# Scores of the two small attentions multiplied in two halves of two row quarters each

### What is the reference?

```python
def attention(q, k, v, mask):
    scores = jnp.einsum('bhqd,bhkd->bhqk', q, k) / jnp.sqrt(jnp.float32(HD))   # HD = 16, 16 heads
    scores = scores * mask - 10000.0 * (1.0 - mask)
    probs = jax.nn.softmax(scores, axis=-1)
    return jnp.einsum('bhqk,bhkd->bhqd', probs, v)
...
ctx = merge_heads(attention(split_heads(q), split_heads(k), split_heads(v), ltor_mask))
x = hidden_states + ctx @ w_ao + b_ao
...
ctx = merge_heads(attention(split_heads(q), split_heads(k), split_heads(v), cross_mask))
x = x + ctx @ w_co + b_co
...
return x + gelu(ln_out @ w1 + b1) @ w2 + b2
```

### Which lines change?

The loops over the score matmuls are reordered. All matmuls of quarters 0 and 1 (every sample b, both t) come first, then all of quarters 2 and 3. Within a half the order is sample, then t, then the two quarters. Each quarter's signal still hangs on its last matmul, so the signals of quarters 0 and 1 now stand in the middle of the stage. Operands, destinations and number of matmuls are the same, and no other engine's program changes.

```diff
                 keys = (kbd, kbd2)[a][g]
-                for p in range(PAIRS):
-                    for t in range(CT):
-                        for b2 in range(2):
-                            b = 2 * p + b2
-                            for r4 in range(4):
-                                r = slice(32 * r4, 32 * r4 + 32)
-                                last = mm(R[g][r4][L * b2:L * b2 + L, p * C + t * P:p * C + (t + 1) * P], qT[g][r, t, b * L:(b + 1) * L],
+                for half in range(2):
+                    for b in range(G):
+                        for t in range(CT):
+                            for r4 in (2 * half, 2 * half + 1):
+                                r, b2 = slice(32 * r4, 32 * r4 + 32), b % 2
+                                last = mm(R[g][r4][L * b2:L * b2 + L, b // 2 * C + t * P:b // 2 * C + (t + 1) * P], qT[g][r, t, b * L:(b + 1) * L],
                                           keys[r, t, :, b * L:(b + 1) * L], start=True, stop=True)
-                                if (p, t, b2) == (PAIRS - 1, CT - 1, 1):
+                                if (b, t) == (G - 1, CT - 1):
                                     last.then_inc(on(g, "s_p"), 1)
```

### What did one profiled run look like?

One profiled execution on the slowest core, in us unless ns is written; L12 is line 12 of the kernel. 1 busy time (PEld: TensorE's weight loads), 2 busy tenths in 40 slices (PEclk: granted clock), 3 DMA queues, 4 the chain that ended last, 5 costly groups with the idle time before them and its releaser, 6 DMA issues.

```text
span 349.3 us, 6455 instructions; the slowest of 8 cores (344.3 to 349.3 us)
## 1 busy us (share of the span) xinstructions
PE 304.7 (87%) x2430; PEld 223.1 (64%) x2430; DVE 218.4 (63%) x489; ACT 179.6 (51%) x488; POOL 123.0 (35%) x128
## 2 busy tenths in 40 slices
PE   2698999999799999999986999976798679797893
PEld 2575676676447777755554678835576557586781
DVE  1456655643756368989765559998758975484103
ACT  2059788877567566636932344426134444363342
POOL 6035644554353734242430430051027711450200
PEclk9999999999999999999998999996999989999998
DMA  8998920000000000000000000000000000000001
GB/s 174 280 286 221 339 65 3 1 2 0 2 0 2 2 2 0 2 0 3 0 3 0 0 2 0 2 2 0 3 0 2 3 0 2 2 0 2 0 0 63
DMA packets 6511, 12.82 MB, mean 37 GB/s; under 512 B 3408, under 2 KB 5584, under 8 KB 5968
## 3 DMA queue, kind: packets, MB, share of 16 engines
q1 hardware_dynamic: 6192, 11.96, 12.2%
q10 hardware_dynamic: 288, 0.44, 0.5%
HBM read 11.87 MB, written 0.52 MB: 35 GB/s over the span
## 4 chain that ended last, share of the span: by engine, by line
PE 66%; DVE 16%; ACT 7%; issue 6%; DMA 2%; SPq 1%; POOL 1%; DVEq 0%; ACTq 0%; POOLq 0%
PE psum L476 10%; PE psum L499 9%; PE psum L517 8%; PE psum L534 6%; PE psum L540 5%; PE psum L788 4%; PE psum L795 3%; PE psum L642 3%; ACT p L883 3%; DVE av L1350 2%; PE psum L470 2%; PE psum L482 2%; DMA fold_w<-in_wts_dram 2%; PE psum L757 2%; PE psum L528 1%
## 5 line engine op out<-in xcount | busy, mean ns | idle before, releaser
L1086 POOL TENSOR_TENSOR p<-p,rs 128x512 f32<-128x512 f32 x64 | 66.5, 1059 | 89.3 <-DVE rs L1250 89.3
L883 ACT ACTIVATE p<-psum,nm 128x256 f32<-128x256 f32 x128 | 59.2, 478 | 21.2 <-DVE nm L1242 16.3
L1242 DVE TENSOR_REDUCE nm<-psum 128x2 f32<-128x512 f32 x64 | 41.7, 679 | 27.8 <-PE psum L476 27.5
L499 PE MATMUL psum<-wts,p 128*128 128x128 f32 x256 | 39.0, 285 | 2.1 <-ACT pt L840 2.1
L499 PEld LDWEIGHTS psum<-wts,p 128*128 128x128 f32 x256 | 28.7, 144 | 16.9 <-issue 12.5
L476 PE MATMUL psum<-c_n,q 64*128 64x256 f32 x128 | 38.1, 424 | 1.2 <-ACT q L865 0.9
L476 PE MATMUL psum<-c_w,q 64*128 64x256 f32 x128 | 37.9, 423 | 0.6 <-ACT p L883 0.5
L840 ACT ACTIVATE pt<-psum 128x512 f32<-128x512 f32 x48 | 28.1, 602 | 19.3 <-PE psum L499 19.2
L517 PE MATMUL psum<-pt,v 128*64 128x256 f32 x256 | 31.6, 386 | 0.0
L476 PEld LDWEIGHTS psum<-c_n,q 64*128 64x128 f32 x128 | 23.2, 199 | 6.3 <-ACT q L865 2.2
L883 ACT ACTIVATION_READ_ACCUMULATOR p<-psum,nm 128x1 f32 x128 | 26.8, 210 | 0.0
(11 more groups left out here) (202 smaller groups left out, 604.9 us busy)
## 6 DMA issues: line engine op xcount, KB each, us to landing
wts<-in_wts_dram SPq DMA_DIRECT2D x1, 3072.0 KB, 19.0
wts<-in_wts_dram SPq DMA_DIRECT2D x1, 2240.0 KB, 16.4
wts<-in_wts_dram SPq DMA_DIRECT2D x1, 1664.0 KB, 8.6
wts<-in_wts_dram SPq DMA_DIRECT2D x1, 1536.0 KB, 10.4
x_n<-in_x_dram SPq DMA_DIRECT2D x4, 128.0 KB, 5.2
c_n<-in_ctx_dram SPq DMA_DIRECT2D x4, 128.0 KB, 4.7
c_w<-in_ctx_dram SPq DMA_DIRECT2D x4, 128.0 KB, 4.9
out_dram<-xh SPq DMA_DIRECT2D x2, 256.0 KB, 2.2
```

Of the source, the lines that this page charges most:

```text
L499: last = tr(turn_bank(i)[:, kt * C + qt * P:kt * C + (qt + 1) * P], p0[:, i % 4, qt, kt * P:(kt + 1) * P], ident)
L883: last = A(p0[:, i % 4, qt, :], use_banks(u)[e][:, qt * C:(qt + 1) * C], ACT.Exp, bias=nm0[:, i % 8, qt:qt + 1], accum_out=rs0[:, i % 8, q ...
L1086: GT(p, p, rs0[:, i % 8].unsqueeze(2).to_broadcast([P, 2, C]), ALU.mult).then_inc(l0_div, 1)
L1242: V.tensor_reduce(nm0[:, i % 8, :], two(use_banks(u)[e]), AX, ALU.max, negate=True).then_inc(l0_max, 1)
```

### How fast was the old version?

| what | value |
|---|---|
| time, median of 3 runs | 352.64 us (349.84 to 357.07) |
| the profiled execution's own time | 351.08 us |
| its span on the slowest core | 349.3 us (cores 344.3 to 349.3) |
| TensorE matmul busy | 304.7 us, 87% |
| VectorE busy | 218.4 us, 63% |
| ScalarE busy | 179.6 us, 51% |
| GpSimd busy | 123.0 us, 35% |
| chain that ended last | PE 66%, DVE 16%, ACT 7%, issue 6% |

### What was predicted before the run?

It took the chain through the score stages, on VectorE or TensorE, as the bound: three stages add nothing, the fourth 0.85 us on TensorE before the MLP, giving 353.5 us, range 350.5 to 356.8 us.

### Faster or slower?

About level: a run takes 0.29% more time than it did.

The changed kernel takes 351.77 us (median of 21 runs), the kernel before 350.92 us (median of 21, the first three among them). The ratio is 1.0029, with a 95% interval of 1.0016 to 1.0042: 0.29% slower, 1.02 us (350.92 x 0.0029), with 0.56 to 1.47 us as the interval. Runs in which one die ran at a lower clock are in the medians and left out of the ratio.

What follows compares the result with a forecast made beforehand.

Steps and rivals of the forecast that it cites:

- nearly all eight tiles were in use and the change leaves four: Score stage: 64 records at 0.108 us stream 6.9 us in 1.2 us, nearly filling eight tiles; the change leaves four at a time.
- the first half comes out after about 1.15 us, as before, and the early release is worth nothing: Score stage: a half takes 0.86 us plus 0.3 us start and drain; first quarters released after 1.15 us, last after 2.0.
- TensorE is held 0.85 us longer each time: Every score stage: the last two quarters are released after 2.0 us, so TensorE is held 0.85 us longer.
- the first two stages lose nothing, as VectorE or something else ends last there: First two score stages: VectorE or something else ends last, so the longer TensorE stage adds nothing.
- the third stage loses nothing and the fourth all of its delay: Third stage: chain goes to VectorE, nothing lost; fourth: the other group's MLP stands right behind the scores and gets 0.85 us.
- The sum: Whole kernel: only the fourth score stage pays, +0.85 us, giving 353.5 us.
- The ways to another time: Whole kernel: 351.7 us if record issue is the limit, 357 us if only two tiles run at a time.
- issue at 0.015 us a record: Score stages: a half is out after 0.7 us, two chain stages start masks 0.5 us earlier each; 351.7 us.
- only two tiles run at a time: Score stages: each stage grows by 2.2 us and the time is 357 us.

### Why the change cost 1.0 us, and where the prediction was right and wrong

**The main cause.** The change makes each of the four score stages 0.58 us longer on TensorE (1.21 to 1.79 us) without releasing the first two row quarters any earlier, and in two of the four stages, the first and the last, other TensorE work of the path stands right behind the scores. In the last stage that is the MLP of the other group, and the whole 0.59 us is still there at the sums with the values of the last attention (22.72 to 23.31 us after the stage's start on all eight cores). From there to the end the quickest cores take 24.1 us in both kernels and the slowest 24.6, so nothing of it is won back. In the first stage it is L652, the matmuls that sum the RWKV outputs of the other group, and 0.30 us of the delay is left at L703, a matmul of the RWKV layer's group norm (9.80 to 10.10 us after the stage's start). With the halves in the first and last stage alone both ways grew by the same amounts and the ratio was 1.0025 (1.0000 to 1.0051); with the halves in the other two alone neither grew and it was 1.0005 (0.9985 to 1.0026).

**That nearly all eight tiles were in use and the change leaves four was right.** A tile is here a part of TensorE of 32 rows by 64 output columns. Before, a stage streams 64 records of 0.109 us in 1.21 us. With four tiles, whether row quarters or column halves, it takes 1.62 us; with two tiles 2.59 us. The page of the Trainium skill TensorEngine Tiling (Array Packing), section Tiling Modes, lists eight tiles for 32 rows by 64 columns and says that tiles work independently; the three lengths, 1.21, 1.62 and 2.59 us, agree.

**That the first half comes out after about 1.15 us, as before, and the early release is worth nothing, was right.** The first mask starts after 1.18 us in the third stage and 1.26 in the fourth, in both kernels. A quarter has eight records on each of its two tiles whatever is done beside it, 0.87 us plus start and drain. Even with one quarter at a time the fourth stage's first mask started only after 1.21 us. The late half was in time, as forecast: the four masks of the fourth stage run through in 2.49 us, 2.48 before. Against a common signal at the end of the longer stage the early one is worth 0.8 us, but that only makes good what the order would cost.

**That TensorE is held 0.85 us longer each time was too large: 0.58 us measured.** The term put the whole second half after the first. The runs show them overlapping: with the two column halves alternating inside a half, the second half's records start at 0.51 us while the first half has until 0.87, and the stage took 1.62 us, so four tiles cost 0.41 us. Another 0.17 us comes from taking t inside the sample, which keeps four matmuls in a row on the two tiles of one column half; alternating the column halves took the stage from 1.79 to 1.62 us.

The page TensorE: Matmul & The Clock Gate of the Trainium skill, section The mechanism, says that matmuls start strictly in program order. The trace with alternating column halves differs: by the rhythm of the starts, records of the second half start at 0.513 us, ahead of records of the first half at 0.596 us and later, and 44 records have started by the one that carries the first half's last signal, though the half has only 32. The measurement decides.

**That the first two stages lose nothing, as VectorE or something else ends last there, failed in the first stage.** In the kernel before, VectorE does run there almost without a gap; the step did not ask who feeds VectorE next. The add of the RWKV outputs on VectorE waits for L652, which stands behind the scores on TensorE. VectorE was busy until just before that add and covered part of the delay; it then waited 0.29 us, and 0.30 us was left at L703 on all eight cores. For the second stage the step was right: with the halves in it, second to third stage stayed at 10.9 us.

**That the third stage loses nothing and the fourth all of its delay was right**, at 0.01 and 0.59 us.

**The sum.** Forecast +0.85 us from one stage; measured 0.59 + 0.30 = 0.89 us from two, and 1.02 us (0.56 to 1.47) by the times. That 0.85 and 0.89 lie so near is luck, two errors that cancel: a term 0.27 us too large and a stage left out, which gives 0.30 us at L703. The forecast of 353.5 us also stood on a median of three runs, 352.64, one of them at 357.07; with 21 runs it is 350.92, so 353.5 us is 2.6 us above the kernel before and not 0.85. Of the distance to the measured time, 353.5 less 351.77, 1.7 of 1.73 us come from that base.

**The ways to another time** did not come about. Had issue at 0.015 us a record set the pace, a half would have been out after 0.7 us and the masks would have started earlier; the third stage's first mask started after 1.18 us as before. Had only two tiles run at a time, a stage was to grow by 2.2 us; the changed order uses four. That price was too large as well: with two tiles at a time, one quarter after another, the stage took 2.59 us, 1.38 us more than before, as the quarters overlap too. And its 357 us put the 2.2 us on two stages, where the forecast let only one pay.

**What stays open.** What the delay of 0.30 us at L703 is worth at the end isn't shown: behind it lies a stretch at the lower clock whose length differs from core to core. The start of the first stage to the start of the second was 31.91 to 33.31 us before and 32.08 to 32.37 us after; the shortest grew by 0.17 us, and the mean of the eight cores did not grow (32.26 and 32.21 us). Two cores of the kernel before show the stretch (columns: the stretch, its length, then PE, PEld, DVE, ACT and POOL busy us with the number of instructions, PEclk, DMA share, GB/s), core 0 and then core 3:

```profile
239.90:243.90 4.00, 4.00 (x24) 3.69 (x21) 3.90 (x8) 1.36 (x4) 0.00 (x0) 0.57 0.00 0
243.90:261.81 17.91, 14.60 (x126) 11.76 (x124) 12.28 (x38) 6.57 (x13) 2.66 (x3) 1.00 0.00 1
```

```profile
238.95:242.95 4.00, 4.00 (x22) 3.62 (x23) 3.90 (x8) 1.36 (x4) 0.00 (x0) 0.50 0.00 0
242.95:262.26 19.31, 16.01 (x127) 12.81 (x125) 12.29 (x38) 6.58 (x13) 2.66 (x3) 0.95 0.00 1
```

On core 3 the clock of 0.50 lasts into the second stretch, and with the same work the way is 1.4 us longer. The first stage's share is therefore shown at L703 and not at the end: the measured 0.56 to 1.47 us fits the fourth stage's 0.59 us alone as well as both together.

### What carries over to other kernels?

Releasing part of a packed stage early gains only if that part finishes earlier: where each small tile has its own fixed share of the stream, half of the tiles need as long as all of them, and what the other half doesn't overlap comes on top (here 0.41 to 0.58 us on 1.21). Before reordering such a stage, count the tiles that each part keeps in use, and let consecutive matmuls go to different ones (here 1.62 in place of 1.79 us). Then look behind the stage on the same engine, not only at the engine that the chain names: what costs is the next piece of TensorE work that someone waits for.

### What did the runs show of the hardware?

- Parts of a packed stage overlap. In three orders (halves by rows with alternating columns, halves by columns, single quarters) the next part's first record starts 0.50 to 0.51 us after the first record of the one before, each time with three of its eight rounds still to start. That each tile holds a few waiting records would explain it; no run took this apart.
- TensorE counted as busy does not mean that its clock is kept. With two tiles at a time core 0 shows TensorE busy 1.07 of 2.00 us in the stretch in which the second stage starts and 2.00 of 2.00 us in the next, and yet the clock fell from 2.4 to 1.2 GHz in that one. It fell in or right behind the second stage on five of eight cores, and the stage took up to 3.29 us in place of 2.59. With four or eight tiles (changed kernel and before) second to third stage was never above 10.97 us, in place of 13.54 to 13.60 on those five cores. This is one execution, and the cause of the fall was not tried by itself.
